# Routed experts' down product: both halves of the weights as one moving operand of 256 columns, folded by two VectorE steps

## The chip, the cores and the metric

The kernel runs on one core of one Trainium2 chip. The metric is the device time of one execution in microseconds (us). Three runs of the kernel before took 1215.5 to 1218.06 us, with a median of 1217.54 us.

## What is computed

One transformer layer over 128 x 64 tokens of width 128: cross attention with gates from boxes, then a mixture of experts. The change touches one step of the second part, cut here to what matters:

```python
scores = sigmoid(xf @ gate_w + bias)              # 8 experts, the best 2 of each token
up = einsum('th,ehi->tei', xf, up_w) + up_b       # 128 -> 512
hact = gelu(up)
eo = einsum('tei,eih->teh', hact, down_w) + down_b   # 512 -> 128, the product that changes
combined = einsum('teh,te->th', eo * 0.1, w)
out = shared + combined                           # then scaled by its largest entry, and added to x
```

## The kernel before

The kernel is four blocks one after the other: attention, a middle block (routing and the shared expert), the routed block, and the block that combines. Only the routed block changes.

Float32 products are made from bfloat16 halves. A number is split into a high half (its rounding) and a low half (the rest), and a product of two split operands is the sum of high x high, low x high and high x low.

The middle block has written the rows of each expert's tokens to `slots_dram`, sorted by expert. The routed block takes them in 72 units of 256 rows (U = 2 groups of 128 tokens). Every engine runs its own stream over the units t = 0 to 71, and semaphores tie the streams together. `run_tiles` unrolls the first 8 units and the last 8, and has a hardware loop of 8 units a turn between them (7 turns). For a unit t:

- SyncE loads the row numbers (`e_numbers`) and the turned halves of the rows (`e_T`), 8 buffers deep. The load of unit t + 8 waits for the up product of t and for the stored result of t.
- TensorE, `up_proj(t)`: 4 blocks (j) of 3 matmuls with 256 moving columns into `e_up_psum` (L923 to L925). ScalarE applies gelu with the bias into `e_hidden` (L896).
- VectorE splits `e_hidden` into `e_hidden_parts`: a cast for the high half (L865) and a subtraction for the low half (L867).
- TensorE, `down_proj(t)`: 4 blocks (j) x 3 products x 2 token groups (k) = 24 matmuls with 128 moving columns (L937). The hidden halves are stationary, the expert's weights move. Each token group has its own bank of `e_down_psum`, of which the first 128 columns are used.
- VectorE, `result(t)`: one addition of `e_down_psum` and the expert's bias into `e_y` (L854).
- GpSimd scatters the two token groups' rows to `results_dram` by two indirect DMAs (L880).

TensorE issues up_proj(t), then down_proj(t - 2), then up_proj(t + 1), and so on. VectorE issues result(t - 2), then the cast of t, then the subtraction of t. `e_down_psum` is not doubled over units: `down_proj(t)` waits on `y_s` for `result(t - 1)`, and `result(t)` waits on `dn_s` for `down_proj(t)`. After the last unit both engines run down_proj and result for units 70 and 71 with nothing of the other products in between. GpSimd waits for `y_s` at each unit, and at the end for all scatters to land; then the combining block begins with the loads of `c_results` on SyncE (L1537).

Of the kernel before, what the change touches and what calls it, by code (L numbers as in the profile page):

```python
# [19 lines left out]
ALU = mybir.AluOpType  # L20
# [3 lines left out]
P = 128  # L24
# [6 lines left out]
U = 2  # L31
NF = 8
E = 8
FB = 4
# [763 lines left out]
def routed_block(nc, ctx, w, d, slots, results, T):  # L798
# [6 lines left out]
    def sem(n):  # L805
        return ctx.enter_context(nc.semaphore(n))

    ld, y_st = [sem(f"e_turned_rows_loaded{q}") for q in range(WAYS)], [sem(f"e_results_stored{q}") for q in range(WAYS)]
    id_ld = [sem(f"e_numbers_loaded{q}") for q in range(WAYS)]
    up_s, gl_s, hh_s, hl_s, dn_s, y_s = (sem(n) for n in (  # L810
        "e_up", "e_gelu", "e_hidden_high", "e_hidden_low", "e_down", "e_result"))
    with ExitStack() as c:
        def sb(n, s, dt=F32):
            return c.enter_context(nc.sbuf_tensor(n, s, dt))

        xT = sb("e_T", [P, WAYS, 2, U * P], BF16)
        hid, hidp = sb("e_hidden", [P, 2, FB, U * P]), sb("e_hidden_parts", [P, 4, 2, FB, U * P], BF16)
        y, idn = sb("e_y", [P, WAYS, U, P]), sb("e_numbers", [P, WAYS, U], I32)
        ph = c.enter_context(nc.psum_tensor("e_up_psum", [P, 2, FB, U * P], F32))
        pd = c.enter_context(nc.psum_tensor("e_down_psum", [P, 2, BANK], F32))  # L820
        block = c.enter_context(nc.Block())
        exp_i, start_i = w["unit_expert"], w["unit_start"]

        def per_unit(x, t):
            return x[:, t:t + 1] if isinstance(t, int) else x[:, bass.ds(t, 1)]

        @block.sync
        def _(sp):
            def load(t, q):
                r = sp.value_load(per_unit(start_i, t), min_val=0, max_val=E * CAP)  # L830
                rows = bass.ds(r, U * P)
                sp.dma_start(idn[:, q, :].unsqueeze(2), slots[rows, P:P + 1].bitcast(I32).rearrange("(k p) n -> p k n", p=P),
                             allow_slow_non_contiguous=True).then_inc(id_ld[q], 16)
                sp.dma_start_transpose(xT[:, q, :, :], slots[rows, 0:P].bitcast(BF16)).then_inc(ld[q], 16)

            for t in range(WAYS):
                load(t, t)

            def body(t, q, i, first, last):
                if not (isinstance(t, int) and t + WAYS >= N):  # L840
                    sp.wait_ge(up_s, t + 1)
                    sp.wait_ge(y_st[q], 16 * U * (i + 1))
                    load(t + WAYS, q)

            run_tiles(sp, N, WAYS, body)

        @block.vector
        def _(dve):
            def result(t, q, i):
                e = dve.value_load(per_unit(exp_i, t), min_val=0, max_val=E)  # L850
                dve.wait_ge(dn_s, t + 1)
                if not (isinstance(t, int) and t < WAYS):
                    dve.wait_ge(y_st[q], 16 * U * i)
                dve.tensor_tensor(y[:, q, :, :], pd[:, :, 0:P],  # L854
                                  w["down_bias"][:, bass.ds(e, 1), :].to_broadcast([P, U, P]),
                                  ALU.add).then_inc(y_s, 1)

            def body(t, q, i, first, last):
                u = q % 2
                if not (isinstance(t, int) and t < 2):  # L860
                    result(t - 2, (q - 2) % WAYS, i - (q < 2))
                dve.wait_ge(gl_s, t + 1)
                if not (isinstance(t, int) and t < 4):
                    dve.wait_ge(dn_s, t - 3)
                dve.tensor_copy(hidp[:, q % 4, 0, :, :], hid[:, u, :, :]).then_inc(hh_s, 1)  # L865
                dve.wait_ge(hh_s, t + 1)
                dve.tensor_tensor(hidp[:, q % 4, 1, :, :], hid[:, u, :, :], hidp[:, q % 4, 0, :, :], ALU.subtract).then_inc(hl_s, 1)  # L867

            run_tiles(dve, N, WAYS, body)
            result(N - 2, WAYS - 2, N // WAYS - 1)  # L870
            result(N - 1, WAYS - 1, N // WAYS - 1)

        @block.gpsimd
        def _(pool):
            def body(t, q, i, first, last):
                pool.wait_ge(y_s, t + 1)
                pool.wait_ge(id_ld[q], 16 * (i + 1))
                hold(pool, w["held_pool"])
                for k in range(U):
                    pool.indirect_dma_start(results, bass.IndirectOffsetOnAxis(idn[:, q, k:k + 1], 0), y[:, q, k, :], None,  # L880
                                            bounds_check=2 * T * P - 1, oob_is_err=False).then_inc(y_st[q], 16)

            run_tiles(pool, N, WAYS, body)
            for q in range(WAYS):
                pool.wait_ge(y_st[q], 16 * U * (N // WAYS))

        @block.scalar
        def _(act):
            def body(t, q, i, first, last):
                u = q % 2  # L890
                e = act.value_load(per_unit(exp_i, t), min_val=0, max_val=E)
                act.wait_ge(up_s, t + 1)
                if not (isinstance(t, int) and t < 2):
                    act.wait_ge(hl_s, t - 1)
                for j in range(FB):
                    ins = act.activation(hid[:, u, j, :], ph[:, u, j, :], ACT.Gelu,  # L896
                                         bias=w["up_bias"][:, bass.ds(e, 1), j:j + 1].rearrange("p e j -> p (e j)"))
                ins.then_inc(gl_s, 1)

            run_tiles(act, N, WAYS, body)  # L900

        @block.tensor
        def _(pe):
            def part(k, e, n, size):
                return w["experts"][:, k, bass.ds(e, 1), n:n + size].rearrange("p e n -> p (e n)")

            eight = [pe.alloc_register(f"unit_experts{q}") for q in range(WAYS)]
            experts, older = [None] * WAYS, [None] * WAYS

            def look_up(t):  # L910
                for q in range(WAYS - 2, WAYS) if not (isinstance(t, int) and t == 0) else ():
                    older[q] = pe.snap(eight[q], min_val=0, max_val=E)
                pe.reg_load(eight, exp_i[:, t:t + WAYS] if isinstance(t, int) else exp_i[:, bass.ds(t, WAYS)])
                for q in range(WAYS):
                    experts[q] = pe.snap(eight[q], min_val=0, max_val=E)

            def up_proj(t, q, i):
                u, e = q % 2, experts[q]
                pe.wait_ge(ld[q], 16 * (i + 1))
                if not (isinstance(t, int) and t < 2):  # L920
                    pe.wait_ge(gl_s, t - 1)
                for j in range(FB):
                    pe.matmul(ph[:, u, j, :], part(0, e, j * P, P), xT[:, q, 0, :], start=True, stop=False)  # L923
                    pe.matmul(ph[:, u, j, :], part(0, e, j * P, P), xT[:, q, 1, :], start=False, stop=False)
                    mm = pe.matmul(ph[:, u, j, :], part(1, e, j * P, P), xT[:, q, 0, :], start=False, stop=True)  # L925
                mm.then_inc(up_s, 1)

            def down_proj(t, q, e):
                pe.wait_ge(hl_s, t + 1)
                if not (isinstance(t, int) and t < 1):  # L930
                    pe.wait_ge(y_s, t)
                for j in range(FB):
                    hi, lo = (part(n, e, (FB + j) * P, P) for n in range(2))
                    for n, weights in ((0, hi), (1, hi), (0, lo)):
                        for k in range(U):
                            toks = slice(k * P, (k + 1) * P)
                            mm = pe.matmul(pd[:, k, 0:P], hidp[:, q % 4, n, j, toks], weights,  # L937
                                           start=(j == 0 and n == 0 and weights is hi), stop=(j == FB - 1 and weights is lo))
                mm.then_inc(dn_s, 1)

            def body(t, q, i, first, last):
                if q == 0:
                    look_up(t)
                up_proj(t, q, i)
                if not (isinstance(t, int) and t < 2):
                    down_proj(t - 2, (q - 2) % WAYS, (experts if q >= 2 else older)[(q - 2) % WAYS])

            run_tiles(pe, N, WAYS, body)
            down_proj(N - 2, WAYS - 2, experts[WAYS - 2])
            down_proj(N - 1, WAYS - 1, experts[WAYS - 1])  # L950


# [734 lines left out]
```

## Time and profile before

| | before |
|---|---|
| median of 3 runs | 1217.54 us |
| profiled execution, its own time | 1218.23 us |
| its span, first to last instruction | 1216.5 us |
| TensorE matmul, busy share | 87% |
| VectorE, busy share | 80% |
| GpSimd, busy share | 57% |
| mean granted TensorE clock | 0.937 of full |

Durations are those of one profiled execution. Busy time of an engine is the union of its instructions; a matmul's record is longer than the distance to the next one, since matmuls are pipelined, so the distance between starts is the pace. "Idle before" is the time an engine stood still just ahead of an instruction, and the name after the arrow is what ended it; "issue" means that nothing which the profile shows was waited for.

### The profile page before, as it was taken

How to read it: one execution, taken by the hardware profiler on the slowest of the kernel's cores; microseconds unless marked ns; L12 is line 12 of the kernel's file. 1: busy time of each engine (PE TensorE's matmuls, PEld its weight loads, DVE VectorE, ACT ScalarE, POOL GpSimd, SP SyncE). 2: the span in 40 equal slices, each digit the busy share in tenths (PEclk: the TensorE clock that was granted, in tenths of full speed). 3: DMA queues.
4: the chain of work that ended last, by engine and by line, in shares of the span. 5: the costliest groups of instructions: out<-in, count | busy, mean ns of one | idle time of the engine just before them, and what ended most of it. 6: DMA issues, size and time to landing. Idle time of an engine off the chain costs nothing. (4 is left out here: it accounts for less than half of the span.)

```text
span 1216.5 us, 49800 instructions
## 1 busy us (share of the span) xinstructions
PE 1058.7 (87%) x17892; PEld 854.0 (70%) x17911; DVE 972.3 (80%) x1802; ACT 808.3 (66%) x1434; POOL 695.3 (57%) x963
## 2 busy tenths in 40 slices
PE   2269999999999999999999994667787999999768
PEld 1248888887878888888878773555565888898723
DVE  6758988888888889888888876847587678888637
ACT  4547777777777777777777755667765555555456
POOL 3436565555555565655555541777774577777700
PEclk9679999999999999999999997569799999999979
DMA  3332111111111111111111104643231444444367
GB/s 111 125 88 43 39 40 37 39 39 38 42 34 42 38 42 36 40 37 39 39 39 41 33 20 138 145 96 69 75 88 34 72 96 91 93 92 93 54 181 234
DMA packets 181335, 84.33 MB, mean 69 GB/s; under 512 B 110350, under 2 KB 174865, under 8 KB 180884
## 3 DMA queue, kind: packets, MB, share of 16 engines
q1 hardware_dynamic: 172564, 66.59, 23.0%
q0 software_dynamic: 8704, 16.87, 4.8%
q8 instruction: 40, 0.66, 0.2%
q14 instruction: 27, 0.22, 0.1%
HBM read 38.33 MB, written 28.26 MB: 55 GB/s over the span
## 5 line engine op out<-in xcount | busy, mean ns | idle before, releaser
L314 POOL TENSOR_TENSOR logits<-logits,inverse_sums 128x512 f32<-128x512 f32 x128 | 136.2, 1085 | 163.2 <-DVE inverse_sums L544 163.2
L604 ACT ACTIVATE mapped_values<-ring_psum 128x512 f32<-128x512 f32 x256 | 152.8, 597 | 105.2 <-PE ring_psum L706 95.5
L880 POOL DMA_INDIRECT results_dram<-e_y,e_numbers x144 | 158.4, 1100 | 70.4 <-issue 42.6
L896 ACT ACTIVATE e_hidden<-e_up_psum,up_biases 128x256 f32<-128x256 f32 x288 | 112.8, 474 | 98.8 <-PE e_up_psum L925 94.1
L706 PE MATMUL ring_psum<-value_map_parts,ctxT_parts 128*64 128x512 bf16 x1536 | 178.0, 381 | 0.0
L411 DVE TENSOR_TENSOR keys_and_queries<-ring_psum,bias_cols 128x512 f32<-128x512 f32 x256 | 164.8, 682 | 2.8 <-PE ring_psum L692 0.8
L1076 POOL DMA_INDIRECT slots_dram<-m_rows,rows_to_fill x128 | 133.1, 1040 | 51.8 <-issue 37.2
L706 PEld LDWEIGHTS ring_psum<-value_map_parts,ctxT_parts 128*64 128x64 bf16 x1536 | 89.4, 111 | 64.8 <-issue 1.8
L517 DVE TENSOR_REDUCE row_maximum<-scores_and_gates_psum 128x8 f32<-128x512 f32 x128 | 82.5, 686 | 57.9 <-PE scores_and_gates_psum L720 57.9
L759 PE MATMUL out_psum<-mapped_values,probs_turned_sb 128*64 128x128 f32 x2048 | 125.9, 276 | 0.7 <-ACT probs_turned_sb L599 0.7
L759 PEld LDWEIGHTS out_psum<-mapped_values,probs_turned_sb 128*64 128x64 f32 x2048 | 110.5, 137 | 11.7 <-issue 10.8
L937 PE MATMUL e_down_psum<-expert_parts,e_hidden_parts 128*128 x1728 | 108.2, 219 | 1.6 <-DVE e_y L854 1.6
L937 PEld LDWEIGHTS e_down_psum<-expert_parts,e_hidden_parts 128*128 128x128 bf16 x1728 | 102.2, 98 | 3.9 <-issue 2.2
L690 PE MATMUL ring_psum<-xT_parts,key_query_weight_parts 128*128 128x128 bf16 x512 | 90.7, 221 | 13.8 <-DVE keys_and_queries L411 13.8
L923 PE MATMUL e_up_psum<-e_T,expert_parts 128*128 128x256 bf16 x288 | 79.8, 277 | 15.3 <-DMA e_T<-slots_dram 9.7
L690 PE MATMUL ring_psum<-ctxT_parts,key_query_weight_parts 128*128 128x128 bf16 x512 | 90.5, 221 | 2.6
L691 PE MATMUL ring_psum<-xT_parts,key_query_weight_parts 128*128 128x128 bf16 x512 | 90.6, 221 | 0.0
L692 PE MATMUL ring_psum<-xT_parts,key_query_weight_parts 128*128 128x128 bf16 x512 | 90.6, 221 | 0.0
L691 PE MATMUL ring_psum<-ctxT_parts,key_query_weight_parts 128*128 128x128 bf16 x512 | 90.2, 220 | 0.0
L867 DVE TENSOR_TENSOR e_hidden_parts<-e_hidden,e_hidden_parts 128x1024 bf16<-128x1024 f32 x72 | 88.2, 1225 | 2.5
L692 PE MATMUL ring_psum<-ctxT_parts,key_query_weight_parts 128*128 128x128 bf16 x512 | 90.2, 220 | 0.0
L538 DVE SCALAR_TENSOR_TENSOR logits<-scores_and_gates_psum,logits 128x1024 f32<-128x1024 f32 x64 | 78.3, 1224 | 9.0 <-PE scores_and_gates_psum L737 5.5
(220 smaller groups left out, 2893.0 us busy)
## 6 DMA issues: line engine op xcount, KB each, us to landing
c_results<-results_dram SPq DMA_DIRECT2D x16, 512.0 KB, 4.0
gate_sides_tile<-gate_sides_dram SPq DMA_DIRECT2D x256, 18.8 KB, 1.7
x_tile<-in_x SPq DMA_DIRECT2D x64, 64.0 KB
ctxT_tile<-in_ctxT SPq DMA_DIRECT2D x64, 64.0 KB, 1.9
key_centres<-key_table_dram SPq DMA_DIRECT2D x64, 64.0 KB, 3.9
x_again<-in_x SPq DMA_DIRECT2D x64, 64.0 KB, 1.8
out<-c_out SPq DMA_DIRECT2D x16, 256.0 KB, 3.5
gate_sides_dram<-x_sb SPq DMA_DIRECT2D x2, 1600.0 KB, 9.1
```

The source lines that it names most:

```text
L314: pool.tensor_tensor(z[:, u, heads, :], z[:, u, heads, :], inv[:, u, heads].unsqueeze(2).to_broadcast([P, HP, S]), ALU.mult).then_inc(p_s, 1)
L411: dve.tensor_tensor(kp[:, heads, :], ring[(n + 2) % 3][:, :, :], biases[:, heads].unsqueeze(2).to_broadcast([P, HK, P]), ALU.add).then_inc ...
L604: act.activation(vp[:, n // 2, n % 2 * K4:(n % 2 + 1) * K4, :], ring[n % 3][:, :, :], ACT.Copy).then_inc(ve_s, 1)
L690: pe.matmul(out, amap[:, 0, cols], of[:, u, 0, :], start=True, stop=False)
L691: pe.matmul(out, amap[:, 0, cols], of[:, u, 1, :], start=False, stop=False)
L692: mm = pe.matmul(out, amap[:, 1, cols], of[:, u, 0, :], start=False, stop=True)
L706: mm = pe.matmul(out, cT[:, u, cpart, toks], bmap[:, bpart, e * HP * P + n % 2 * BANK:e * HP * P + (n % 2 + 1) * BANK], start=(k == 0), st ...
L759: mm = pe.matmul(AO[toks, :], pT[:, j, toks], vp[:, b, j, :], start=(j == 0), stop=(j == HP - 1))
L880: pool.indirect_dma_start(results, bass.IndirectOffsetOnAxis(idn[:, q, k:k + 1], 0), y[:, q, k, :], None, bounds_check=2 * T * P - 1, oob_ ...
L896: ins = act.activation(hid[:, u, j, :], ph[:, u, j, :], ACT.Gelu, bias=w["up_bias"][:, bass.ds(e, 1), j:j + 1].rearrange("p e j -> p (e j)"))
L937: mm = pe.matmul(pd[:, k, 0:P], hidp[:, q % 4, n, j, toks], weights, start=(j == 0 and n == 0 and weights is hi), stop=(j == FB - 1 and we ...
L1076: pool.indirect_dma_start(slots, bass.IndirectOffsetOnAxis(dest[:, k, c * Q + q:c * Q + q + 1], 0), row[:, c % R, q, k, :], None).then_inc ...
```

## The change

The down product's high and low weights are read side by side, as one moving operand of 256 columns in two runs. For each block and token group there are now two matmuls: the hidden high half against both weight halves into 256 columns of the bank, and the hidden low half against the high weights into the first 128 columns. `result` now has two VectorE steps: the second 128 columns plus the bias into `e_y`, then, after a wait for that step (`yl_s`), the first 128 columns plus `e_y`. Only the second one raises `y_s`.

```diff
-                dve.tensor_tensor(y[:, q, :, :], pd[:, :, 0:P],
+                dve.tensor_tensor(y[:, q, :, :], pd[:, :, P:2 * P],
                                   w["down_bias"][:, bass.ds(e, 1), :].to_broadcast([P, U, P]),
-                                  ALU.add).then_inc(y_s, 1)
+                                  ALU.add).then_inc(yl_s, 1)
+                dve.wait_ge(yl_s, t + 1)
+                dve.tensor_tensor(y[:, q, :, :], pd[:, :, 0:P], y[:, q, :, :], ALU.add).then_inc(y_s, 1)
...
+            def both_parts(e, n):
+                return w["experts"][:, :, bass.ds(e, 1), n:n + P].rearrange("p k e n -> p k (e n)")
...
                 for j in range(FB):
-                    hi, lo = (part(n, e, (FB + j) * P, P) for n in range(2))
-                    for n, weights in ((0, hi), (1, hi), (0, lo)):
-                        for k in range(U):
-                            toks = slice(k * P, (k + 1) * P)
-                            mm = pe.matmul(pd[:, k, 0:P], hidp[:, q % 4, n, j, toks], weights,
-                                           start=(j == 0 and n == 0 and weights is hi), stop=(j == FB - 1 and weights is lo))
+                    both = both_parts(e, (FB + j) * P)
+                    for k in range(U):
+                        toks = slice(k * P, (k + 1) * P)
+                        pe.matmul(pd[:, k, 0:2 * P].rearrange("p (n m) -> p n m", n=2), hidp[:, q % 4, 0, j, toks], both, start=(j == 0), stop=False)
+                        mm = pe.matmul(pd[:, k, 0:P], hidp[:, q % 4, 1, j, toks], part(0, e, (FB + j) * P, P), start=False, stop=(j == FB - 1))
```

## Rows read from the trace of the kernel before

**Rows 1.** The page's busy time, share of the span and instructions of each engine.
```profile
PE 1058.7 (87%) x17892; PEld 854.0 (70%) x17911; DVE 972.3 (80%) x1802; ACT 808.3 (66%) x1434; POOL 695.3 (57%) x963
```

**Rows 2.** Busy time by stretch: length, each engine's busy us, granted clock, DMA share, GB/s.
```profile
1011.00:1101.00 90.00, 85.88 (x1152) 80.38 (x1152) 77.10 (x98) 50.21 (x129) 69.31 (x65) 1.00 0.41 92
1152.00:1163.00 11.00, 0.05 (x1) 0.08 (x1) 0.00 (x0) 0.00 (x0) 4.39 (x5) 0.70 0.01 0
```

**Rows 3.** Instruction groups, 940 to 1165 us: count, busy us, mean ns, idle before.
```profile
L880 POOL DMA_INDIRECT results_dram<-e_y,e_numbers x144 | 158.4, 1100 | 70.4 <-issue 42.6 <-DVE e_y L854 27.8
...
L937 PE MATMUL e_down_psum<-expert_parts,e_hidden_parts 128*128 x1728 | 108.2, 219 | 1.6 <-DVE e_y L854 1.6
L937 PEld LDWEIGHTS e_down_psum<-expert_parts,e_hidden_parts 128*128 128x128 bf16 x1728 | 102.2, 98 | 3.9 <-issue 2.2
...
L854 DVE TENSOR_TENSOR e_y<-e_down_psum,down_biases 128x256 f32<-128x256 f32 x72 | 30.5, 424 | 32.7 <-PE e_down_psum L937 26.7 <-issue 4.8
```

**Rows 4.** Timeline of TensorE and its weight loads over one unit: start, length, instruction.
```profile
1001.16 1.44 PEld L937 LDWEIGHTS e_down_psum<-expert_parts,e_hidden_parts 128*128 128x128 bf16 x24
...
1001.27 1.50 PE L937 MATMUL e_down_psum<-expert_parts,e_hidden_parts 128*128 x24
...
1002.61 0.27 PE L923 MATMUL e_up_psum<-e_T,expert_parts 128*128 128x256 bf16 x1
...
1003.92 1.50 PE L937 MATMUL e_down_psum<-expert_parts,e_hidden_parts 128*128 x24
```

**Rows 5.** Timeline of VectorE over one unit.
```profile
1097.89 0.42 DVE L854 TENSOR_TENSOR e_y<-e_down_psum,down_biases 128x256 f32<-128x256 f32 x1
1098.23 0.97 DVE L865 CAST e_hidden_parts<-e_hidden 128x1024 bf16<-128x1024 f32 x1
1099.24 1.23 DVE L867 TENSOR_TENSOR e_hidden_parts<-e_hidden,e_hidden_parts 128x1024 bf16<-128x1024 f32 x1
1100.54 0.42 DVE L854 TENSOR_TENSOR e_y<-e_down_psum,down_biases 128x256 f32<-128x256 f32 x1
```

**Rows 6.** Timeline of VectorE ahead of the first result.
```profile
950.30 0.69 DVE L865 CAST e_hidden_parts<-e_hidden 128x1024 bf16<-128x1024 f32 x1 [0.37 <-ACT e_hidden L896]
951.03 1.23 DVE L867 TENSOR_TENSOR e_hidden_parts<-e_hidden,e_hidden_parts 128x1024 bf16<-128x1024 f32 x1
952.17 0.42 DVE L854 TENSOR_TENSOR e_y<-e_down_psum,down_biases 128x256 f32<-128x256 f32 x1
```

**Rows 7.** Timeline of GpSimd in the stretch of rows 5.
```profile
1097.70 0.98 POOL L880 DMA_INDIRECT results_dram<-e_y,e_numbers  x1 [0.30 <-issue]
1098.99 1.06 POOL L880 DMA_INDIRECT results_dram<-e_y,e_numbers  x1 [0.30 <-issue]
```

**Rows 8.** Timeline of the last two units, TensorE and VectorE.
```profile
1147.40 1.51 PE L937 MATMUL e_down_psum<-expert_parts,e_hidden_parts 128*128 x24 [0.82 <-DVE e_y L854]
1149.73 1.51 PE L937 MATMUL e_down_psum<-expert_parts,e_hidden_parts 128*128 x24 [0.82 <-DVE e_y L854]
...
1149.06 0.42 DVE L854 TENSOR_TENSOR e_y<-e_down_psum,down_biases 128x256 f32<-128x256 f32 x1
1151.38 0.42 DVE L854 TENSOR_TENSOR e_y<-e_down_psum,down_biases 128x256 f32<-128x256 f32 x1 [1.91 <-PE e_down_psum L937]
```

**Rows 9.** Timeline around one turn of the loop: TensorE's weight load, VectorE, GpSimd.
```profile
1011.70 0.10 PEld L923 LDWEIGHTS e_up_psum<-e_T,expert_parts 128*128 x1 [1.16 <-issue]
...
1014.78 0.42 DVE L854 TENSOR_TENSOR e_y<-e_down_psum,down_biases 128x256 f32<-128x256 f32 x1 [1.50 <-PE e_down_psum L937]
...
1016.10 1.98 POOL L880 DMA_INDIRECT results_dram<-e_y,e_numbers  x1 [0.66 <-issue]
```

**Rows 10.** Timeline from the last scatters to the next block's first load.
```profile
1155.34 0.98 POOL L880 DMA_INDIRECT results_dram<-e_y,e_numbers  x1 [0.30 <-issue]
1156.63 0.98 POOL L880 DMA_INDIRECT results_dram<-e_y,e_numbers  x1 [0.30 <-issue]
1162.91 2.04 SPq L1537 DMA_DIRECT2D c_results<-results_dram  x4
```

More of the change, by code:

```diff
@@ L809, in routed_block @@
     id_ld = [sem(f"e_numbers_loaded{q}") for q in range(WAYS)]
-    up_s, gl_s, hh_s, hl_s, dn_s, y_s = (sem(n) for n in (
-        "e_up", "e_gelu", "e_hidden_high", "e_hidden_low", "e_down", "e_result"))
+    up_s, gl_s, hh_s, hl_s, dn_s, yl_s, y_s = (sem(n) for n in (
+        "e_up", "e_gelu", "e_hidden_high", "e_hidden_low", "e_down", "e_result_low", "e_result"))
     with ExitStack() as c:
```

## The prediction

> **What bounds the kernel now.** I read the page first. TensorE is busy for 87% of the span, VectorE for 80%, GpSimd for 57% [rows 1]. That is a mean over four blocks, so the busy time by stretch comes next. In the middle of the routed block TensorE is busy 85.88 of 90 us at full clock, VectorE 77.10 and GpSimd 69.31 [rows 2]. Three engines are thus close to the limit, and an edit that takes from one and gives to another has to be priced as a pace. The groups of instructions give the size: 1728 matmuls of the down product, 72 results of 424 ns ahead of which VectorE stood idle 26.7 us for TensorE, 144 scatters [rows 3].
>
> The timeline gives the pace. Down products start at 1001.27 and 1003.92: 2.65 us a unit [rows 4]. Of that the down product takes 1.34 (1001.27 to 1002.61) and the up product 1.31, with no gap. On VectorE a unit is result to cast 0.34, cast to subtraction 1.01, subtraction to result 1.30, together 2.65 [rows 5]. The cast took 0.97 there, against 0.69 where GpSimd was not scattering [rows 5, 6]; so VectorE's own need is smaller. GpSimd's, with the fixed 0.30 ahead of each scatter that does not count as busy, is 0.30 + 0.98 + 0.30 + 1.06 = 2.64 [rows 7].
>
> Results start from 952.17 to 1151.38: 199.2 us for 71 distances [rows 6, 8]. In the same timeline 52 of them are 2.54 to 2.75, three (the first and the last two) 2.32 to 2.33, and 16 are 2.78 to 3.96, where TensorE stood still, for instance 1.16 us at the turn of its loop [rows 9]. After the last result ends (1151.80) GpSimd needs until 1157.61, as it is about a unit behind, and the next block starts 5.30 later [rows 10]. TensorE does nothing in those 11 us [rows 2].
>
> **The change on TensorE.** Columns streamed do not change: 24 x 128 = 3072 before, 8 x 256 + 8 x 128 = 3072 after. Eight weight loads and eight matmuls go. A load is 98 ns long [rows 3], but loads start (1.44 - 0.10) / 23 = 58 ns apart and matmuls (1.50 - 0.22) / 23 = 56 ns apart [rows 4], so loads are hidden and removing them frees only what a matmul costs beyond its columns. The up product's twelve matmuls of 256 columns take 1.31 us, 109 ns each [rows 4]. The new down product is 8 x 109 + 8 x 56 = 1.32 us instead of 1.34: 0.02 gained. That its moving operand now has two runs of 128 columns no row shows; as two separate 128-column matmuls it would cost 112 instead of 109 ns, so the bounds are 0.02 gained and nothing. I take 0.02. TensorE's own need is 2.63.
>
> The Trainium skill ("TensorE: Matmul & The Clock Gate", Back-to-back issue gap) gives about 81 ns for each load-and-matmul pair of 128 columns in a sustained stream; by that removing eight pairs would free much more. This trace has 56 ns, so it disagrees; the rival below takes the rule's side.
>
> **The change on VectorE.** A second step of the same shape, 0.42 us, with a wait for the first one. A dependent step starts 0.04 after the other's end (950.30 + 0.69 to 951.03), while an independent one starts 0.08 before it (1097.89 + 0.42 to 1098.23) [rows 5, 6]. So first step to second is 0.46 us. Queued behind the new wait are the cast and the subtraction of the unit two ahead; down_proj(t + 2) needs them two units later, so their being 0.46 late stalls nobody. VectorE's own need becomes 0.46 + 0.34 + 0.73 (undisturbed cast to subtraction) + 1.14 (the shortest subtraction to result) = 2.67 [rows 5, 6].
>
> **The ring between the two.** The bank of `e_down_psum` is single. down_proj(t) waits for result(t - 1) and result(t) for down_proj(t). The last two units show this ring alone: the down product starts at 1147.40, the result at 1149.06 (1.66), ends at 1149.48 (0.42), and the next down product starts at 1149.73 (0.25): 2.33 us [rows 8]. Today it is hidden under TensorE's 2.65, as the up product fills the 0.67. The change lengthens it: 2.33 + 0.46 - 0.02 = 2.77. This is longer than TensorE's 2.63 and VectorE's 2.67, so the ring sets the pace. The up product still fits (2.77 - 1.32 = 1.45 against 1.31), and TensorE stands idle 0.14 a unit. Queued behind the waiting down product is only the next up product, whose gelu ScalarE has time for.
>
> **The sum.** 52 regular distances x (2.77 - 2.65) = +6.2. The three at 2.33 become 2.77: +1.3. The 16 long ones are set by TensorE's stall and absorb the longer ring, less 0.02 each: -0.3. The last result is two steps: +0.46. So the last result ends 7.7 later. GpSimd needs 2.64 and now gets 2.77, so it catches up. The smallest distance from a result's end to its first scatter is 0.90 (1014.78 + 0.42 to 1016.10) [rows 9]; then 0.98 + 0.30 + 0.98 makes a tail of 3.2 instead of the 5.8 of today [rows 8, 10]. Some lag stays (a scatter that starts during VectorE's subtraction is held, 1.98 instead of 0.98 [rows 9]); I take a tail of 3.6, -2.2. The bounds are 3.2 and the 5.8 of today. SyncE's loads, eight units ahead, get more time than now. Net: 7.7 - 2.2 = +5.5. The profiled execution's 1218.23 would be 1223.7; from the median, 1217.5 + 5.5 = 1223.0. I predict 1223.
>
> **Rivals.**
>
> *VectorE becomes the bound* (chance 0.22). If casts stay disturbed at 0.97 and subtraction to result stays at the 1.30 of rows 5 instead of 1.14, a unit is 0.46 + 2.65 = 3.11, and 52 x 0.46 plus some 9 for the rest is +33. For it: rows 5 show no idle time on VectorE. Against: there the next result could not start sooner since the down product had only just ended, and a GpSimd that waits for VectorE starts its scatters after the cast. Halfway, at 2.87, it is 52 x 0.22 + 1.6 + 0.46 - 2.2 = +11.3, 1229. I take that as its time; it decides from a VectorE chain above 2.77 on.
>
> *The second step costs only its 0.34* (chance 0.12). If the wait for the first step is free, the ring is 2.33 + 0.34 - 0.02 = 2.65 and nothing changes in the 52 distances; three grow by 0.32, and the end by 0.34: +1.3, 1218.8, with GpSimd's lag as before. The cast-to-subtraction row speaks against it [rows 6].
>
> The Trainium skill ("VectorE: DVE Perf Modes", The DRAIN you can't avoid) says that a semaphore between two VectorE steps costs nothing extra; the rows here show 0.12 between the two kinds of start.
>
> *Weight loads set the pace* (chance 0.04), the case that ends on the other side. If the down product's pace were its loads', eight fewer would free 8 x 0.058 = 0.47 us. TensorE's need falls to 2.18, the ring to 2.32, and VectorE's 2.67 binds: 52 x 0.02 = +1.0, three distances unchanged, the long ones shorter by up to 0.47 each, some 6 in all, +0.46 and -2.2: 1211. It decides once a unit gains more than 0.14 + 0.02 on the ring. Against it are the matmul starts, 56 ns apart, which 128 columns at 2.4 GHz nearly fill [rows 4].
>
> *The scatter's lag stays* (chance 0.08): the tail remains 5.8 and the time is 1225.
>
> **How the numbers follow.** The ring has 0.54, with a range of its own of 1220 to 1226 (the ring's latency could be 0.03 off in either way, 52 times, and the tail by 0.4 to 2.2). The range reaches from just below the free-step case to past the half-way case of VectorE: 1217 to 1231. What a measurement of this kernel can tell from no change is 0.2%, 2.4 us. Faster: the weight-load case and a little of the unknown, 0.05. Same: the free step, and the part of the ring's case below 1220, 0.16. Slower: 0.79.
>
> **What the new profile should show.** Down product starts 2.77 us apart in the regular units; idle time of TensorE before L937 with the result as its releaser, about 52 x 0.14 = 7 us or more, instead of 1.6 [rows 3]. 16 matmuls in a unit with the 256-column ones 109 ns apart. A second result step 0.46 after the first. Undisturbed casts of 0.69 in most units. The last scatter ending 3.2 to 4 us after the last result. Clock still at full. The prediction is wrong if the two-run moving operand streams slower, if VectorE shows no idle time before its first result step (then its chain binds), or if the distances stay at 2.65.

## The result, and the profile after

The changed kernel took 1221.03 us (median of 6 runs, 1219.9 to 1222.19) against 1217.24 us of the kernel before (6 runs): a ratio of 1.0036, 95% interval 1.0022 to 1.005. That is slower by 2.7 to 6.1 us. The forecast was 1223, slower.

The profiled execution has a span of 1219.7 us, 3.2 more than before. The page and the stretches, as in [rows 1, 2] (the last stretch is the one in which TensorE has nothing to do):

```profile
PE 1065.7 (87%) x17316; PEld 841.7 (69%) x17335; DVE 996.3 (82%) x1874; ACT 808.6 (66%) x1434; POOL 702.3 (58%) x963
```

```profile
1011.00:1101.00 90.00, 86.68 (x876) 72.55 (x874) 83.34 (x126) 49.17 (x126) 70.80 (x63) 1.00 0.41 91
...
1156.50:1166.70 10.20, 0.00 (x0) 0.00 (x0) 0.00 (x0) 0.00 (x0) 3.94 (x4) 0.63 0.01 0
```

TensorE is as busy as before, VectorE busier by 24 us in all, the clock is full in both. TensorE's 86.7 of 90 us do not show that it waits, because a matmul's record is longer than the distance to the next one's start, and the last one of a burst reaches into the gap behind it. The groups of instructions, as in [rows 3]:

```profile
L882 POOL DMA_INDIRECT results_dram<-e_y,e_numbers x144 | 163.6, 1136 | 69.7 <-DVE e_y L858 43.8 <-issue 25.9
...
L941 PE MATMUL e_down_psum<-expert_parts,e_hidden_parts 128*128 x576 | 103.3, 273 | 4.1 <-DVE e_y L858 3.1
L942 PE MATMUL e_down_psum<-expert_parts,e_hidden_parts 128*128 x576 | 98.9, 219 | 0.0
...
L941 PEld LDWEIGHTS e_down_psum<-expert_parts,e_hidden_parts 128*128 128x128 bf16 x576 | 56.2, 98 | 25.5 <-issue 19.6
...
L867 DVE CAST e_hidden_parts<-e_hidden 128x1024 bf16<-128x1024 f32 x72 | 49.2, 683 | 10.3 <-ACT e_hidden L898 10.3
L854 DVE TENSOR_TENSOR e_y<-e_down_psum,down_biases 128x256 f32<-128x256 f32 x72 | 30.6, 424 | 11.2 <-PE e_down_psum L942 9.0
L858 DVE TENSOR_TENSOR e_y<-e_down_psum,e_y 128x256 f32<-128x256 f32 x72 | 30.5, 424 | 2.5
```

The row that tells the story is the weight load of the down product: it now has 25.5 us of idle time ahead of it, most of it put down to "issue", where it had 3.9. GpSimd's row is easily misread. Its idle time is put down to the result for 43.8 us instead of 27.8, but in all it is 69.7 us, before 70.4, and ahead of 142 of the 144 scatters it is the fixed 0.30 us, whatever name stands behind it. GpSimd in the middle of the block, and the cast that starts meanwhile:

```profile
1079.03 1.17 POOL L882 DMA_INDIRECT results_dram<-e_y,e_numbers  x1 [0.30 <-DVE e_y L858]
1080.50 0.98 POOL L882 DMA_INDIRECT results_dram<-e_y,e_numbers  x1 [0.30 <-issue]
1081.79 1.17 POOL L882 DMA_INDIRECT results_dram<-e_y,e_numbers  x1 [0.30 <-DVE e_y L858]
...
1081.43 0.68 DVE L867 CAST e_hidden_parts<-e_hidden 128x1024 bf16<-128x1024 f32 x1
```

GpSimd's own chain is now 0.30 + 0.98 + 0.30 + 1.17 = 2.75 us a unit, which with rounding is the whole pace, where it was 2.64 before [rows 7]. The second scatter of a unit starts 0.36 into the cast and lasts longer for it (1.17 instead of 1.06), so GpSimd has no slack in this kernel. Nor does it set the pace: the run with two banks below leaves GpSimd's program as it is, and there the same scatters go at 2.66 a unit. One unit on VectorE, and TensorE's down product beside it:

```profile
1021.11 0.42 DVE L858 TENSOR_TENSOR e_y<-e_down_psum,e_y 128x256 f32<-128x256 f32 x1
1021.45 0.68 DVE L867 CAST e_hidden_parts<-e_hidden 128x1024 bf16<-128x1024 f32 x1
1022.17 1.23 DVE L869 TENSOR_TENSOR e_hidden_parts<-e_hidden,e_hidden_parts 128x1024 bf16<-128x1024 f32 x1
1023.42 0.42 DVE L854 TENSOR_TENSOR e_y<-e_down_psum,down_biases 128x256 f32<-128x256 f32 x1
1023.88 0.42 DVE L858 TENSOR_TENSOR e_y<-e_down_psum,e_y 128x256 f32<-128x256 f32 x1
```

```profile
1019.10 0.27 PE L941 MATMUL e_down_psum<-expert_parts,e_hidden_parts 128*128 x1
1019.21 0.22 PE L942 MATMUL e_down_psum<-expert_parts,e_hidden_parts 128*128 x1
1019.26 0.27 PE L941 MATMUL e_down_psum<-expert_parts,e_hidden_parts 128*128 x1
...
1021.78 0.28 PE L941 MATMUL e_down_psum<-expert_parts,e_hidden_parts 128*128 x1
```

The second steps are 2.77 us apart (1021.11 to 1023.88). First step to second is 0.46, second to cast 0.34, cast to subtraction 0.72, subtraction to the next first step 1.25. The second step ends at 1021.53 and the next down product starts at 1021.78, the same 0.25 as in [rows 8]. A 256-column matmul and a 128-column one together take 0.165 us (1019.10 to 1019.26 and so on, eight pairs in 1.32), so the two-run moving operand costs nothing extra.

Of the 71 distances between results, 62 are 2.76 to 2.87 us and nine are longer (3.13 to 3.63), six of these 3.6 at turns of the loop. The end of the block, as in [rows 8, 10]:

```profile
1155.60 0.42 DVE L854 TENSOR_TENSOR e_y<-e_down_psum,down_biases 128x256 f32<-128x256 f32 x1 [1.88 <-PE e_down_psum L942]
1156.06 0.42 DVE L858 TENSOR_TENSOR e_y<-e_down_psum,e_y 128x256 f32<-128x256 f32 x1
...
1160.42 0.98 POOL L882 DMA_INDIRECT results_dram<-e_y,e_numbers  x1 [0.30 <-issue]
1166.69 0.39 SPq L1541 DMA_DIRECT2D c_results<-results_dram  x1
```

The last result ends at 1156.48 and the last scatter at 1161.40, a tail of 4.92 where it was 5.81; the next block begins 5.29 later, as before. From the first result's start (951.49, before 952.17) to the last result's end it is 204.99 us, before 199.63: 5.4 more. With the shorter tail that is 4.5. The first result stood 0.7 earlier in this profile; nothing ahead of it is changed.

### The profile page after: what moved, and what is told of

It reads as the page before. It is cut to its first block and busy times, and to the rows that moved or that the text cites. A ratio compares the mean times of both kernels' runs of the same rounds, so it can differ in the third digit from the quotient of the medians.

```text
span 1219.7 us, 48432 instructions
## 1 busy us (share of the span) xinstructions
PE 1065.7 (87%) x17316; PEld 841.7 (69%) x17335; DVE 996.3 (82%) x1874; ACT 808.6 (66%) x1434; POOL 702.3 (58%) x963
## 5 line engine op out<-in xcount | busy, mean ns | idle before, releaser
L882 POOL DMA_INDIRECT results_dram<-e_y,e_numbers x144 | 163.6, 1136 | 69.7 <-DVE e_y L858 43.8
L941 PE MATMUL e_down_psum<-expert_parts,e_hidden_parts 128*128 x576 | 103.3, 273 | 4.1 <-DVE e_y L858 3.1
L942 PE MATMUL e_down_psum<-expert_parts,e_hidden_parts 128*128 x576 | 98.9, 219 | 0.0
```

The source lines that it names most:

```text
L941: pe.matmul(pd[:, k, 0:2 * P].rearrange("p (n m) -> p n m", n=2), hidp[:, q % 4, 0, j, toks], both, start=(j == 0), stop=False)
```

## The experiments

Each kernel was timed in five rounds beside the kernel before; ratios are to it.

**The two VectorE steps alone, with narrow matmuls.**

```diff
-                    for n, weights in ((0, hi), (1, hi), (0, lo)):
+                    for n, weights, at_ in ((0, hi, 0), (1, hi, 0), (0, lo, P)):
...
-                            mm = pe.matmul(pd[:, k, 0:P], hidp[:, q % 4, n, j, toks], weights,
+                            mm = pe.matmul(pd[:, k, at_:at_ + P], hidp[:, q % 4, n, j, toks], weights,
```

> The two VectorE steps alone, with the 24 narrow matmuls of before (the product of the low weights now goes to the second 128 columns, so two steps are needed and nothing is left out). The ring theory: the ring is 2.33 + 0.46 = 2.79 us, regular distances of results 2.79, that is 0.02 above the changed kernel, +1 us, about 1222. VectorE-chain theory: the same chain as in the changed kernel, 2.77, 1221. On the stretches where TensorE stands still (12.5 us above the pace in 16 distances before, 6.9 in nine after): if fewer TensorE instructions made them rarer they come back here, about +4, 1226; if the slack that the longer ring gives to SyncE's loads did, they stay at nine and about 7 us.

Measured: 1226.6 us, ratio 1.0086 (1.007 to 1.0102). The regular distance is 2.79, as the ring says. There are nine long distances again, so the seven shorter standstills of before are gone here too; but the long ones are 3.22 to 4.29, six of these 4.10 to 4.29 at turns of the loop. The changed kernel has 3.6 there. The rows are TensorE's last down product ahead of such a turn and the first up product behind it, in this kernel and in the changed one:

```profile
1011.45 1.51 PE L942 MATMUL e_down_psum<-expert_parts,e_hidden_parts 128*128 x24
1014.18 0.28 PE L928 MATMUL e_up_psum<-e_T,expert_parts 128*128 128x256 bf16 x1 [1.22 <-ACT e_hidden L898]
```

```profile
1009.78 0.28 PE L941 MATMUL e_down_psum<-expert_parts,e_hidden_parts 128*128 x1
...
1011.96 0.28 PE L928 MATMUL e_up_psum<-e_T,expert_parts 128*128 128x256 bf16 x1 [0.69 <-ACT e_hidden L898]
```

From start to start it is 2.73 us with 24 load-and-matmul pairs and 2.18 with 16, although the 24 stream only 0.02 us longer. So with the same two VectorE steps a turn is 0.55 us shorter with 16 instructions fewer (8 loads, 8 matmuls). (ScalarE is named as the releaser, but had long been done.) The number of instructions is not all of it: at turns of the loop this distance is 2.68 to 2.88 here and 2.33 to 2.54 in the kernel before, both with 24 pairs, so it grows with the ring too. And no run changed the number of instructions without the width of the matmuls. That the number is what counts is the likely reading, not shown.

**The 256-column matmuls alone**, one VectorE step; high half x low weights is left out of the result.

```diff
-                dve.tensor_tensor(y[:, q, :, :], pd[:, :, P:2 * P],
+                dve.tensor_tensor(y[:, q, :, :], pd[:, :, 0:P],
                                   w["down_bias"][:, bass.ds(e, 1), :].to_broadcast([P, U, P]),
-                                  ALU.add).then_inc(yl_s, 1)
-                dve.wait_ge(yl_s, t + 1)
-                dve.tensor_tensor(y[:, q, :, :], pd[:, :, 0:P], y[:, q, :, :], ALU.add).then_inc(y_s, 1)
+                                  ALU.add).then_inc(y_s, 1)
```

> The 256-column matmuls alone, with one VectorE step; the product of the hidden high half and the low weights is computed into the second 128 columns and left out of the result. Ring and TensorE theory: the pace is TensorE's 2.63, 52 x 0.02 = 1 us below before, 1216. If fewer TensorE instructions make its standstills rarer, 4 to 5 us more go, 1212. If weight loads had set the pace, a unit would lose up to 0.47 us and the time would fall to about 1195 to 1200.

Measured: 1215.0 us, ratio 0.9992 (0.9981 to 1.0003), no difference that can be told. The undisturbed distances are 2.63 and the turns 3.4 to 3.6 instead of 3.8 to 4.0, but little comes of it, for another wait grows: TensorE's waits for turned rows grow to 11.3 us, from 9.7 in the same row of before.

```profile
L926 PE MATMUL e_up_psum<-e_T,expert_parts 128*128 128x256 bf16 x288 | 79.8, 277 | 14.1 <-DMA e_T<-slots_dram 11.3 <-ACT e_hidden L896 2.1 <-issue 0.4
```

Between 950 and 1150 us, so without the start of the block, these waits are 5.2 us here, 3.5 before and 0.7 in the changed kernel. Weight loads do not set the pace: eight fewer a unit freed 0.02.

**The changed kernel with its result doubled over units**, so that the ring is cut.

```diff
-        pd = c.enter_context(nc.psum_tensor("e_down_psum", [P, 2, BANK], F32))
+        pd = c.enter_context(nc.psum_tensor("e_down_psum", [P, 2, 2, BANK], F32))
...
-                if not (isinstance(t, int) and t < 1):
-                    pe.wait_ge(y_s, t)
+                if not (isinstance(t, int) and t < 2):
+                    pe.wait_ge(y_s, t - 1)
```

> The changed kernel with the down product's result doubled over units (four banks), so that down_proj(t) waits for result(t - 2) and the ring is cut. The ring theory: the pace falls from 2.77 to VectorE's own 2.67 or what its chain then shows (2.67 to 2.72), 5 to 7 us less, 1214 to 1217, and TensorE's idle time before the down product goes from 3.1 us listed to about none. VectorE-chain theory: the pace stays at 2.77 and the time at 1221.

Measured: 1216.96 us, ratio 1.0006 (0.9994 to 1.0017), against 1.0036 for the changed kernel. The distance falls to 2.65 to 2.66, and VectorE works without a pause:

```profile
1044.66 0.42 DVE L854 TENSOR_TENSOR e_y<-e_down_psum,down_biases 128x256 f32<-128x256 f32 x1
1045.11 0.42 DVE L858 TENSOR_TENSOR e_y<-e_down_psum,e_y 128x256 f32<-128x256 f32 x1
1045.45 0.69 DVE L867 CAST e_hidden_parts<-e_hidden 128x1024 bf16<-128x1024 f32 x1
1046.17 1.23 DVE L869 TENSOR_TENSOR e_hidden_parts<-e_hidden,e_hidden_parts 128x1024 bf16<-128x1024 f32 x1
1047.32 0.42 DVE L854 TENSOR_TENSOR e_y<-e_down_psum,down_biases 128x256 f32<-128x256 f32 x1
```

That is VectorE's own need, 0.45 + 0.34 + 0.72 + 1.15 = 2.66, and TensorE's idle time ahead of the down product's weight loads is down from 25.5 to 8.9 us. So the second step costs through the ring, not through VectorE's time. TensorE waits 8.4 us for turned rows between 950 and 1150 us here.

**The kernel before with the same doubling.**

> The kernel before with the same doubling. The ring theory: the ring of 2.33 is hidden under TensorE's 2.65, so the 52 regular distances stay at 2.65; only the three at 2.33 could shrink, 1217 (at most 1 us less). If doubling has a worth of its own that has nothing to do with the second step, it shows here too, with 3 us or more.

Measured: 1216.19 us, ratio 0.9999 (0.9987 to 1.0011). Doubling alone is worth nothing: there the ring was hidden.

**One more dependent step.**

```diff
+                dve.tensor_tensor(y[:, q, :, :], pd[:, :, 0:P], y[:, q, :, :], ALU.add).then_inc(yl_s, 1)
+                dve.wait_ge(yl_s, 2 * t + 2)
+                dve.tensor_tensor(y[:, q, :, :], y[:, q, :, :], y[:, q, :, :], ALU.max).then_inc(y_s, 1)
```

> The changed kernel with one more dependent VectorE step of the same size (the larger of e_y and itself, so nothing changes in the result) ahead of the signal that TensorE waits for. The ring theory: the regular pace goes from 2.77 to 2.77 + 0.46 = 3.23. On the nine long distances two theories part: if TensorE's standstill is hidden behind the longer ring (what the prediction said), they stay at about 3.6 and the time is 1221 + 62 x 0.46 + 0.46 = 1250; if TensorE cannot run ahead while it waits for the ring, so that the standstill comes on top, they grow by 0.46 too, to 4.05, and the time is 1254.

Measured: 1251.43 us, ratio 1.0298 (1.0282 to 1.0313).

```profile
1029.67 0.42 DVE L854 TENSOR_TENSOR e_y<-e_down_psum,down_biases 128x256 f32<-128x256 f32 x1
1030.13 0.42 DVE L858 TENSOR_TENSOR e_y<-e_down_psum,e_y 128x256 f32<-128x256 f32 x1
1030.59 0.42 DVE L860 TENSOR_TENSOR e_y<-e_y 128x256 f32<-128x256 f32 x1
1030.93 0.68 DVE L869 CAST e_hidden_parts<-e_hidden 128x1024 bf16<-128x1024 f32 x1
...
1032.90 0.42 DVE L854 TENSOR_TENSOR e_y<-e_down_psum,down_biases 128x256 f32<-128x256 f32 x1
```

Each dependent step is 0.46 after the one before it and the distance is 3.23, as forecast to the hundredth. The turns grow only from 3.60 to 3.70 to 3.74 (with up to 0.2 more in the distance behind them), so from a ring of 2.77 on a turn's standstill is mostly absorbed by a longer ring. Between the rings of 2.33 and 2.79, with the same narrow matmuls, it is less so: the turns grew from 3.76 to 3.96 in the kernel before to 4.10 to 4.29. The prediction's "absorb the longer ring" holds in part.

**GpSimd's last eight units in its loop**, on the changed kernel and on the kernel before: the tail was to be shorter.

```diff
-            run_tiles(pool, N, WAYS, body)
+            run_tiles(pool, N, WAYS, body, 0)
```

> The changed kernel with GpSimd's last eight units left inside its hardware loop instead of unrolled after it. In the changed kernel the first scatter of a unit starts 1.76 us after its result until unit 56, where GpSimd leaves its loop, and 3.05 from there on; the last scatter ends 4.9 after the last result. Theory one, the lag jumps because GpSimd stands still on leaving the loop and the cast of VectorE then holds it there: the lag stays 1.76, the tail is 3.6 to 3.8 and the time 1220. Theory two, the lag jumps for another reason (a slow transfer, the number of rows in a unit): it jumps at unit 56 or 57 again, tail 4.9 and time 1221.

> The kernel before with the same edit on GpSimd. Theory one: the lag stays at 1.8 to 2.0 to the end, the tail falls from 5.8 to about 4.5 and the time by 1.3 us, 1215. Theory two: no change, 1216.4.

Measured: 1221.64 us (1.0045, 1.0031 to 1.006) and 1217.03 us (1.0007, 0.9997 to 1.0017): nothing. The first theory fell, and it could not have held: it takes unit 56 for the place where GpSimd leaves its loop, but the loop has units 8 to 63, so unit 56 begins its last turn, and the edit changes units 64 to 71 alone. The rows are GpSimd in the changed kernel and in the edited one, at unit 56:

```profile
1115.58 0.98 POOL L882 DMA_INDIRECT results_dram<-e_y,e_numbers  x1 [0.30 <-issue]
1117.75 1.55 POOL L882 DMA_INDIRECT results_dram<-e_y,e_numbers  x1 [1.19 <-issue]
1119.61 1.20 POOL L882 DMA_INDIRECT results_dram<-e_y,e_numbers  x1 [0.30 <-DVE e_y L858]
```

```profile
1116.48 0.98 POOL L882 DMA_INDIRECT results_dram<-e_y,e_numbers  x1 [0.30 <-issue]
1118.65 1.55 POOL L882 DMA_INDIRECT results_dram<-e_y,e_numbers  x1 [1.19 <-issue]
```

The standstill of 1.19 us comes at the same scatter in both: the second of unit 56, the 242nd indirect DMA of the program (128 are in the middle block). It is there in the kernel before too, at 1113.98. The distance from a result's end to its first scatter, GpSimd's lag, goes from 1.76 to 3.05 us at this place in the changed kernel and stays there for 13 units. In the edited one it stays until a distance of 3.84 us between two results, three before the end, lets it fall; its tail is 3.73 us, but its last result ends 1.20 us later than in the changed kernel's profile (1157.68 against 1156.48), and the time is the same. Why that scatter was not found out.

**Two banks and another order on VectorE**: the second result step goes between the cast and the subtraction, so that no step follows the one that it needs.

```diff
+                dve.tensor_copy(hidp[:, q % 4, 0, :, :], hid[:, u, :, :]).then_inc(hh_s, 1)
+                if late:
+                    result(t - 2, (q - 2) % WAYS, i - (q < 2))
+                dve.wait_ge(hh_s, t + 1)
```

> The 256-column matmuls with the result doubled over units (four banks) and VectorE's order changed: first result step of t - 2, cast of t, second result step of t - 2, subtraction of t, so that no step follows the one that it depends on. VectorE's chain was 2.65 with two banks alone; if the dependent starts cost what the rows say, it becomes 0.34 + 0.60 + 0.34 + 1.14 = 2.42 and TensorE's 2.63 sets the pace, as with one step: about 1 us below before, 1215. If the two steps cost VectorE their length wherever they stand, the pace stays at 2.65 and the time at 1217.

Measured: 1244.96 us, ratio 1.0224 (1.0201 to 1.0246). Both expectations missed it.

```profile
L887 POOL DMA_INDIRECT results_dram<-e_y,e_numbers x144 | 186.2, 1293 | 69.3 <-DVE e_y L860 35.1 <-issue 34.1
...
L933 PE MATMUL e_up_psum<-e_T,expert_parts 128*128 128x256 bf16 x276 | 75.7, 274 | 29.1 <-DMA e_T<-slots_dram 23.1 <-ACT e_hidden L903 5.5 <-issue 0.2
```

VectorE's chain is indeed shorter (the first distances are 2.40), but a scatter now lasts 1293 ns on the mean, where with two banks and the old order it was 1088. With the fixed 0.30 ahead of each, two of them are 3.19 us a unit, and the mean distance between results is 3.14: GpSimd sets the pace, SyncE's loads wait for its stores (24.9 us between 950 and 1150, in the changed kernel 3.6), and TensorE for the loads (23.1 us). That GpSimd is the bound here is seen from its lag, which grows from 0.94 us to between 3.6 and 7.8; in the kernel with three steps a scatter is just as long on the mean (1319 ns), but the lag stays at 1.16 and the ring sets the pace. What holds the scatters is the cast and the subtraction, as in [rows 9]: a scatter that starts in the first 0.5 us of the subtraction ends 0.86 us after the subtraction's end in nearly all cases, in this kernel, in the changed one and in the one before. Here many start 0.18 into it and last 1.89 us.

**Row numbers loaded by ScalarE.** SyncE issues two loads a unit, 2.72 us apart in its own timeline and 22.4 us for eight units, about the same as TensorE's. From unit 8 on, ScalarE now issues the loads of the row numbers, and the loads of the turned rows wait for the up product alone. These are two changes in one edit, and no run tells which of them helps.

```diff
                     sp.wait_ge(up_s, t + 1)
-                    sp.wait_ge(y_st[q], 16 * U * (i + 1))
...
                 ins.then_inc(gl_s, 1)
+                if not (isinstance(t, int) and (t + 2 < WAYS or t + 2 >= N)):
+                    v, n = (q + 2) % WAYS, i + (q + 2 >= WAYS)
+                    r = act.value_load(per_unit(start_i, t + 2), min_val=0, max_val=E * CAP)
+                    act.wait_ge(y_st[v], 16 * U * n)
+                    act.dma_start(idn[:, v, :].unsqueeze(2), slots[bass.ds(r, U * P), P:P + 1].bitcast(I32).rearrange("(k p) n -> p k n", p=P),
+                                  allow_slow_non_contiguous=True).then_inc(id_ld[v], 16)
```

> The kernel before with less on SyncE: from unit 8 on ScalarE issues the loads of the row numbers, and SyncE's loads of the turned rows wait for the up product alone and no longer for the stored result. In the kernel before TensorE waits for turned rows for 3.5 us in all after the start. If SyncE is close to the bound (its loads run at 22.4 us for eight units, TensorE at the same), these waits go, 2 to 3 us less, 1213.5 to 1214.5. If not, 1216.4.

> The same edit on the changed kernel, whose ring sets 2.77. Ring theory: SyncE has slack here, TensorE waited for turned rows only 0.7 us, so the regular distances stay at 2.77 and the time at 1220 to 1221. If the loads set the pace of the changed kernel, it falls by more than 2 us.

> The same edit on the 256-column matmuls with two steps and two banks over units. There TensorE waited for turned rows for 8.4 us, and the time was that of before. SyncE theory: without these waits the shorter turns of the loop show, 5 to 8 us less, 1209 to 1212, below both kernels. Other theory, GpSimd's 2.64 a unit or VectorE's 2.65 takes all of it: 1215 to 1217.

> The run below both kernels (two banks over units, row numbers loaded by ScalarE) with the 24 narrow matmuls and the one VectorE step of before, so that only the edit under study is missing. If the 256-column matmuls earn their place by fewer TensorE instructions at the turns of the loop, this one is about as fast as before with the numbers on ScalarE, 1213.5 to 1214.5, some 5 us above. If two banks and the lighter SyncE do it alone, 1209 to 1210.

| kernel | us | ratio, 95% interval |
|---|---|---|
| before, numbers on ScalarE | 1214.5 | 0.9983 (0.9971 to 0.9996) |
| changed, numbers on ScalarE | 1220.23 | 1.004 (1.0027 to 1.0053) |
| changed, two banks, numbers on ScalarE | 1209.16 | 0.9939 (0.9918 to 0.9959) |
| before, two banks, numbers on ScalarE | 1211.58 | 0.9959 (0.9945 to 0.9973) |

The first three came out as expected. The changed kernel's ring leaves SyncE slack, so a lighter SyncE gives it nothing; with the ring cut, it shows. The third is faster than both kernels. Its loop turn, on VectorE:

```profile
1010.41 0.42 DVE L854 TENSOR_TENSOR e_y<-e_down_psum,down_biases 128x256 f32<-128x256 f32 x1
...
1013.32 0.42 DVE L854 TENSOR_TENSOR e_y<-e_down_psum,down_biases 128x256 f32<-128x256 f32 x1 [0.17 <-issue]
```

A turn is 2.9 us, 0.25 above the pace of 2.66, where it was 3.91 in [rows 9]'s kernel and is 3.54 to 3.59 in the fourth kernel, with two banks and narrow matmuls. TensorE's 2.63 lets it run ahead of VectorE by some 0.03 us a unit, which over the seven units between turns is an estimated 0.2 us and pays for a part of the turn. The fourth fell between its two expectations. On the medians the 256-column matmuls are worth 2.4 us of the 7, but the two intervals overlap, so their share is not settled; two banks and the lighter SyncE do most.

## Why the prediction was right

**The pace.** Forecast 2.77 from the ring of the last two units plus one dependent step; measured 2.77, 2.79 with narrow matmuls and 3.23 with a third step. Cutting the ring brought 2.66, VectorE's own need, forecast as 2.67. These are four points for one mechanism. One phrase of the prediction is off: the 0.67 us that "the up product fills" are the result step and the way back to TensorE. What the old ring leaves TensorE between two down products is 2.33 - 1.34 = 0.99, and the up product's 1.31 fills that.

**TensorE.** 0.02 us a unit was forecast for the 256-column matmuls and 0.02 measured (2.65 to 2.63 with one step). The Trainium skill's 81 ns a pair ("TensorE: Matmul & The Clock Gate", Back-to-back issue gap) has no support here.

**The cost of the wait.** 0.46 from first to second step, as the cast and the subtraction had shown. The rival in which the wait is free, with the Trainium skill's rule behind it ("VectorE: DVE Perf Modes", The DRAIN you can't avoid), is out: dependent steps start 0.46 apart and independent ones 0.34, both of 0.42 us.

**VectorE as the bound.** The rival needed disturbed casts; they are 683 ns on the mean, before 770. The reason given against the rival, that GpSimd would wait for the result, is not what happened: GpSimd does not wait. The first scatter of a unit ends 0.05 us after the cast's start (1081.48 and 1081.43 in the rows above), where in [rows 5, 7] it ended 0.45 after it and the cast took 0.97.

**The sum.** Last result: +7.7 forecast, +5.4 in the trace. Tail: -2.2 forecast, -0.9. Net +5.5 against +4.5 in the trace and +3.8 in the medians. Three terms were mis-sized, and that the sum came out within 1.7 us of the medians is in part luck.

The first is "the 16 long ones, less 0.02 each: -0.3". These 16 places fell by 3.7 us: before, they held 12.5 us above the pace; after, nine hold 6.8, while the pace under them rose. Two things are behind it. A turn is shorter with TensorE's 16 fewer instructions a unit, by 0.5 us against the narrow kernel with two steps. And the small standstills of before are all but gone in every kernel with the ring at 2.77 or more (eight to ten long distances instead of 16), while TensorE's waits for turned rows fall from 3.5 to 0.7 us: SyncE, at its limit before (it waited for stored results for 0.7 us between 950 and 1150), now waits 3.6 us and so has slack. The lighter SyncE took some of them from the kernel before as well: 10.1 us above the pace instead of 12.5.

The second is "52 regular distances x (2.77 - 2.65) = +6.2". These places cost +7.3. The 52 were not all 2.65: behind each turn stood 2.55, 2.74 and 2.56, and their mean is 2.64; now those three are 2.78, 2.86 and 2.77.

The third is the tail, and here a step of the mechanism failed: "GpSimd needs 2.64 and now gets 2.77, so it catches up". Its need rose with the pace, to 2.77, because its scatters meet the cast at another place. The lag was 1.76 to 2.05 in most of the middle of the block before as well, it is 1.76 now, and once the standstill at unit 56 has put it to 3.05 it stays there for 13 units instead of falling by 0.13 a unit. What shortened the tail by 0.9 are the last two distances: they grow from 2.33 to 2.77 while GpSimd's unit there takes 2.58 in both kernels.

**The marker.** I had said that TensorE's idle time would be listed ahead of the down product's matmuls with the result as its releaser, 7 us or more. The matmuls have 4.1. The wait stands ahead of the weight load instead, 25.5 us in all, of it 19.6 as "issue". 59 of these waits are 0.22 to 0.36 us. They count from the end of the up product's last load (1021.44 in the unit above), ahead of the end of its last matmul, so they are longer than the 0.14 us that TensorE loses a unit, and the 7 us of the forecast can't be read off this row. The starts of the down products show the wait.

**What the change is made of.** The second step alone costs +10.2 us, the wide matmuls alone nothing that can be told, both together +3.8. The parts do not add up. The rows bear out this reading: the wide matmuls' shorter turns are taken by SyncE's loads where these are the limit, and are kept where the ring has given SyncE slack.

## What to carry to other kernels

When a step is added between two engines that hand a single buffer back and forth, price the whole ring and not the busy time of either: read the ring where nothing else covers it (here the last two units), add the step with its dependent start, and compare with the pace. A ring hidden by 0.3 us has room for 0.3 us. Then look at which other engine is within a few per cent of the same pace, because it takes what the next edit frees.

## What the runs showed that was not expected

- A turn of the hardware loop costs TensorE more the more instructions stand ahead of it and the longer the ring: from the last down product to the next up product it is 2.73 us with 48 loads and matmuls and two steps, 2.18 with 32, though the streaming differs by 0.02; with two banks and numbers on ScalarE it is 2.12 to 2.17 and 1.75 to 1.79.
- GpSimd's scatter is held by VectorE's subtraction, an operation with two operands in SBUF, as well as by the cast: 1.69 to 1.98 us instead of 0.98 (the 1.98 in [rows 9]), and 1293 ns on the mean when the order on VectorE is changed. Nearly every held scatter ends 0.86 us after the subtraction's end. The Trainium skill ("SBUF — State Buffer", Who interferes with whom) says that a VectorE instruction with two inputs in SBUF contends with a GpSimd instruction that reads SBUF, and infers that it leaves the making of descriptors alone. This scatter reads its row numbers from SBUF and makes descriptors as well, so the rows agree with the first and do not settle the second.
- These holds tie GpSimd's steps to VectorE's. In the changed kernel its lag has two steady values, 1.76 and 3.05 us, and 0.13 us of slack a unit does not bring it from one to the other.
- The 242nd indirect DMA of the program is preceded by a standstill of 1.0 to 1.2 us in 12 of the 14 profiles (not with the other order on VectorE, and not in the last kernel of the table). What it is was not found out.
